# The product of the negated maxima with the block pattern moved from VectorE to GpSimd, with all engine orders and PSUM banks made anew

**Profiler page.** How to read it: one execution, slowest core, us unless ns; L and a number is a source line. 1 busy time by engine, 2 the same in 40 slices (tenths; PEclk the granted TensorE clock), 3 DMA queues, 4 the chain that set the end, 5 groups by cost and what they waited for, 6 DMA issues and landing times. The chain is left out here.

```text
span 173.0 us, 3166 instructions; the slowest of 8 cores (163.7 to 173.0 us)
## 1 busy us (share of the span) xinstructions
PE 142.2 (82%) x1118; PEld 107.8 (62%) x1118; DVE 121.3 (70%) x298; ACT 76.2 (44%) x150; POOL 58.8 (34%) x93
## 2 busy tenths in 40 slices
PE   6669479999999999999999989789798559584370
PEld 6658268555766966978698858546666348362240
DVE  1369999775563954658338829738998877999960
ACT  2462302066736976350263052154597065483202
POOL 8221917970000625001542000397004346430422
PEclk9999998888888888888888888888888757768556
DMA  4798669891000000000000000000000000000001
GB/s 123 179 229 231 130 152 287 241 278 44 0 0 4 2 0 0 0 4 0 0 4 2 2 0 4 0 0 4 0 0 4 2 0 2 0 4 30 0 30 61
DMA packets 11327, 8.87 MB, mean 51 GB/s; under 512 B 1328, under 2 KB 11056, under 8 KB 11312
## 3 DMA queue, kind: packets, MB, share of 16 engines
q1 hardware_dynamic: 10624, 8.28, 18.2%
q10 hardware_dynamic: 688, 0.39, 0.9%
HBM read 8.14 MB, written 0.52 MB: 50 GB/s over the span
## 5 line engine op out<-in xcount | busy, mean ns | idle before, releaser
L446 POOL TENSOR_TENSOR ve<-mv,eps_ln 128x1 f32<-128x1 f32 x12 | 3.3, 271 | 62.4 <-DVE mv L997 39.8
L1497 PEld LDWEIGHTS bank<-v_sb,probT 128*128 128x128 f32 x128 | 17.7, 223 | 1.0 <-ACT probT L665 0.9
L1515 PE MATMUL bank<-wo_w,oT 128*128 128x256 f32 x64 | 18.3, 441 | 0.0
L1497 PE MATMUL bank<-v_sb,probT 128*128 128x65 f32 x128 | 18.1, 305 | 0.0
L1085 DVE SCALAR_TENSOR_TENSOR stage<-bank,conv_sb,stage 128x127 f32<-128x127 f32 x64 | 17.5, 340 | 0.2 <-ACT stage L722 0.2
L951 DVE TRANSPOSE_TENSOR_REDUCE tmax<-bank 128x16 f32<-128x512 f32 x16 | 10.8, 697 | 9.8 <-PE bank L1468 6.3
L1388 PE MATMUL bank<-xt_h,w_h 128*128 128x256 f16 x40 | 11.2, 279 | 5.6 <-DVE xt_l L907 4.1
L1011 DVE TENSOR_TENSOR bank<-bank,maskT 128x512 f32<-128x512 f32 x16 | 10.6, 679 | 7.1 <-PE bank L1573 7.1
L1515 PEld LDWEIGHTS bank<-wo_w,oT 128*128 128x128 f32 x64 | 13.6, 222 | 3.1 <-issue 0.9
L722 ACT ACTIVATE stage<-bank,conv_sb 128x128 f32<-128x128 f32 x32 | 11.8, 469 | 7.0 <-PE bank L1388 4.2
L1650 PE MATMUL bank<-ident,stage 128*128 128x128 f32 x32 | 6.5, 348 | 6.5 <-ACT stage L744 6.0
(11 more groups left out here) (158 smaller groups left out, 332.2 us busy)
## 6 DMA issues: line engine op xcount, KB each, us to landing
stage<-in_w_t SPq DMA_DIRECT2D x2, 1024.0 KB, 11.3
stage<-in_w_qkv SPq DMA_DIRECT2D x8, 128.0 KB, 6.2
wo_w<-in_w_o SPq DMA_DIRECT2D x1, 1024.0 KB, 14.9
stage<-in_w_qkv SPq DMA_DIRECT2D x2, 256.0 KB, 5.0
ct_in<-in_ctx_t SPq DMA_DIRECT2D x2, 256.0 KB, 6.7
x_in<-in_x SPq DMA_DIRECT2D x1, 512.0 KB, 9.4
out<-x_in SPq DMA_DIRECT2D x4, 128.0 KB, 1.7
xt_in<-in_x_t ACTq DMA_DIRECT2D x2, 128.0 KB, 5.1
```

The costliest lines, as they stand in the source:

```text
L1497: last = mm(bank[A_W[b][u]][:, (h - lo) * (DH + 1):(h - lo + 1) * (DH + 1)], probT[:, b % 2, g, i, :], v_sb[:, b, g, :], start=True, stop= ...
L1515: last = mm(bank[A_WO[b]][:, 0:D], oT[:, b % 2, c, :], wo_w[:, c, :], start=(c == 0), stop=(c == OC - 1))
```

**Starting point.**

- Time, median of 3 runs: 167.81 us (167.4 to 168.03)
- Span of the profiled execution, slowest core: 173.0 us
- Spans of the cores: 163.7 to 173.0 us
- Mean granted clock of core 0 and core 5: 0.808 and 0.941
- PE busy: 142.2 us (82%)
- DVE busy: 121.3 us (70%)
- ACT busy: 76.2 us (44%)
- POOL busy: 58.8 us (34%)

**Computes.**

```python
def attn(x, Wq, Wkv, Wo, bo):            # rotary; 16 heads over 4 key/value heads
    dots = einsum('bhid,bhjd->bhij', q, k) * 64 ** -0.5
    return (einsum('bhij,bhjd->bhid', softmax(dots), v)) @ Wo + bo
def xattn(query, ctx, mask, ...):        # 16 heads of 16
    scores = einsum('bhqd,bhkd->bhqk', q, k) / 4 + mask * -1e9
    return (softmax(scores) @ v) @ Wo.T + bo
def ffn(x, w1, conv_w, conv_b, w2):      # bit_linear: 8 bit tokens, ternary weights
    h = bit_linear(x, w1)                # 256 -> 1024
    h = silu(depthwise_conv1d(h) + conv_b)
    return bit_linear(h, w2)             # 1024 -> 256
x = layernorm(x + attn(x, ...))
x = layernorm(x + xattn(x, ctx_1024, mask, ...))
x = layernorm(x + ffn(x, ...))
```

**Patch.**

`a_own_blocks` and `b_own_blocks` are issued by GpSimd (`pool`) in place of VectorE (`dve`), with the same operands. As the maxima are then read by another engine than the one that writes them, `a_negative` and `b_negative` wait until the product two batches earlier is done. The lists of steps of all four compute engines have new orders, every PSUM bank number is new, and so are the waits for free banks. The steps themselves are as before.

```diff
+            def a_own_blocks(b):
+                pool.wait_ge(k_mask, 1)
+                pool.wait_ge(a_nmax, b + 1)
+                wait_from(pool, a_shifted, b - 1)
+                pool.tensor_tensor(shift[:, b % 2, :, :], nmax[...]...broadcast_to([P, 16, 32]),
+                                  block_mask[:, :, :], ALU.mult).then_inc(a_blocks, 1)
...
             def a_negative(b):
                 dve.wait_ge(a_mturned, b + 1)
+                wait_from(dve, a_blocks, b - 1)
                 dve.tensor_reduce(nmax[...], ..., AX.X, ALU.max, negate=True).then_inc(a_nmax, 1)
-
-            def a_own_blocks(b):
-                dve.wait_ge(k_mask, 1)
-                dve.wait_ge(a_nmax, b + 1)
-                wait_from(dve, a_shifted, b - 1)
-                dve.tensor_tensor(shift[...], nmax[...]..., block_mask[:, :, :], ALU.mult).then_inc(a_blocks, 1)
```

The same is done for `b_own_blocks` and `b_negative`. In TensorE's order, old and new from the fourth shift of self attention to the shift of cross batch 2:

```diff
-            a_shift(3)
-            b_scores(0, (a_oT, 7), (b_q, 1))
-            a_project_out(1, 0, (a_exp, 13))
-            a_project_out(1, 1)
-            a_project_out(1, 2)
-            a_project_out(2, 0, (a_exp, 14))
-            a_turn_out(2, 1, (a_exp, 15))
-            a_weigh(2, 2, (a_exp, 16))
-            b_turn_max(0, (a_res, 2))
...
-            b_turn_max(1, (b_q, 3))
-            a_weigh(3, 2, (a_oT, 10))
-            b_shift(1)
-            b_scores(2, (a_o, 12), (b_nmax, 2), (b_exp, 5))
-            a_turn_out(3, 1, (b_exp, 6))
-            a_turn_out(3, 2, (b_exp, 7))
-            b_weigh(1, (b_exp, 8))
-            b_turn_raw(0, (a_oT, 11))
-            a_project_out(3, 1)
-            b_turn_raw(1, (a_oT, 12))
-            a_project_out(3, 2)
-            b_turn_out(0, (b_raw, 2))
-            b_project_out(0, (b_o, 1))
-            b_turn_out(1, (a_res, 4))
-            b_turn_max(2, (b_oT, 1))
-            b_project_out(1, (b_o, 2))
-            a_transpose_x1(3, (b_res, 1))
-            b_shift(2)
+            a_shift(3)
+            a_weigh(2, 1)
+            a_weigh(2, 2, (a_o, 7))
+            b_project_q(0, (a_exp, 15))
+            a_weigh(3, 0, (a_exp, 16))
+            a_weigh(3, 1)
+            b_scores(0, (a_o, 10))
...
+            b_scores(1, (a_o, 12))
+            a_project_out(3, 0, (b_exp, 1))
+            a_transpose_x1(2, (b_exp, 3))
+            a_turn_out(3, 2)
+            a_project_out(3, 1)
+            a_project_out(3, 2)
+            b_project_q(2)
+            b_weigh(0)
+            b_turn_max(1)
+            b_scores(2, (b_raw, 1), (b_nmax, 2))
+            b_shift(1)
+            b_turn_raw(0, (b_exp, 5))
+            b_turn_out(0)
+            b_weigh(1)
+            a_transpose_x1(3)
+            b_project_out(0)
+            b_turn_max(2, (a_x1T, 4))
+            b_turn_raw(1)
+            b_project_q(3, (b_res, 1))
+            b_turn_out(1)
+            b_shift(2)
```

And from the second up projection of feed-forward batch 2 to the end:

```diff
-            c_project_up(2, 1, (c_right, 3))
-            c_project_down(0, (c_bc2, 1))
-            c_spread_scale(1, (b_res, 4))
-            c_transpose_in(3, (c_right, 4))
-            c_turn_h(2, 0, (c_xl, 3))
-            c_project_up(3, 0, (c_amax2, 3))
-            c_project_up(3, 1, (c_amax2, 4))
-            c_turn_h(2, 1, (c_res, 1))
-            c_project_down(1, (c_bc2, 2))
-            c_turn_h(3, 0, (c_right, 5))
-            c_turn_h(3, 1, (c_xl, 4))
-            c_spread_scale(2, (c_amax2, 5))
-            c_spread_scale(3, (c_right, 6))
-            c_project_down(2, (c_right, 7))
-            c_project_down(3, (c_amax2, 6))
+            c_project_up(2, 1)
+            c_spread_scale(0)
+            c_spread_scale(1, (c_bc2, 1))
+            c_transpose_in(3)
+            c_project_up(3, 0)
+            c_project_up(3, 1)
+            c_project_down(0)
+            c_turn_h(2, 0, (c_right, 6))
+            c_turn_h(2, 1)
+            c_turn_h(3, 0, (c_right, 8))
+            c_turn_h(3, 1)
+            c_spread_scale(2)
+            c_project_down(1)
+            c_spread_scale(3)
+            c_project_down(2)
+            c_project_down(3)
```

More of the change, by code:

```diff
@@ L46 @@
 SCALE_VECTOR, SCALE_POOL = ((0, 1), (1, 1), (2, 0), (2, 1), (3, 0), (3, 1)), ((0, 0), (1, 0))
[L49 to L74, removed]
+K_PROJ = (4, 1)
+Q_PROJ = ((5, 1), (3, 7), (6, 5), (3, 4))
+A_V = (4, 4)
+TABLES_T = 2
+MASK_T = 7
+A_S = ((0, 7, 1, 6), (3, 4, 2, 5), (3, 2, 5, 1), (7, 3, 0, 6))
+A_MAXT = (4, 0, 0, 4)
+A_W = ((1, 6, 7), (4, 7, 4), (1, 4, 1), (6, 2, 5))
+A_OT = ((1, 0, 0), (7, 0, 4), (7, 1, 5), (7, 5, 4))
+A_WO = (6, 5, 1, 6)
+A_X1T = (2, 2, 3, 2)
+B_K = (5, 5)
+B_V = (2, 3)
+B_Q = (0, 7, 3, 7)
+B_S = ((6, 4, 3, 0), (1, 7, 5, 2), (4, 0, 3, 6), (7, 5, 4, 1))
+B_MAXT = (2, 0, 2, 3)
+B_W = (4, 5, 3, 5)
+B_RT = (1, 1, 2, 4)
+B_OT = (1, 5, 2, 6)
+B_WO = (7, 2, 3, 4)
+C_X = (6, 6, 6, 5)
+C_UP = ((0, 2), (6, 3), (7, 0), (3, 4))
+C_TH = ((1, 4), (2, 3), (0, 2), (4, 1))
+C_SPREAD = (2, 2, 7, 2)
+C_DOWN = (6, 4, 3, 7)
+W_TOTAL = 4
 def count(per_batch, b, j):
@@ L553, in _ @@
             a_sum(5, 0)
+            a_xbias(0)
             a_sum(5, 1)
-            ternary_clamp(0)
-            ternary_clamp(1)
+            a_xbias(1)
+            a_own_blocks(1)
+            a_xbias(2)
+            a_xbias(3)
+            a_own_blocks(2)
             a_rsd(0)
@@ L562, in _ @@
             x1_bias(1)
+            ternary_clamp(0)
+            ternary_clamp(1)
+            b_own_blocks(0)
             a_rsd(2)
@@ L799, in _ @@
             a_exps(1, 3)
[L800 to L803, removed]
+            a_outT(0, 2)
+            a_outT(1, 0)
+            a_outT(1, 1)
             a_exps(2, 0)
@@ L807, in _ @@
             a_exps(2, 3)
+            ternary_round(0)
+            a_outT(1, 2)
             a_x1s(0)
[L809 to L813, removed]
             a_exps(3, 0)
@@ L817, in _ @@
             a_exps(3, 3)
+            b_queries(0)
+            ternary_round(1)
+            a_outT(2, 0)
             a_outT(2, 1)
+            a_x1s(1)
             a_outT(2, 2)
-            a_x1s(1)
+            a_outT(3, 0)
+            a_outT(3, 1)
+            ternary_shift(0)
+            ternary_shift(1)
+            b_queries(1)
             b_exps(0, 0)
@@ L1212, in _ @@
             a_moments(0)
+            ternary_scale()
+            a_inverse(1, 2)
+            a_divide(1, 2)
             a_col_max(3, 0)
@@ L1240, in _ @@
             a_moments(2)
[L1241 to L1254, removed]
             a_inverse(3, 2)
             a_divide(3, 2)
+            b_mask_scores(1, 0)
+            b_mask_scores(1, 1)
+            b_mask_scores(1, 2)
+            b_mask_scores(1, 3)
+            b_col_max(1, 0)
+            b_col_max(1, 1)
+            b_col_max(1, 2)
+            b_col_max(1, 3)
+            a_residual(3)
+            b_negative(1)
+            a_stats(3)
+            a_moments(3)
             b_mask_scores(2, 0)
             b_mask_scores(2, 1)
+            b_mask_scores(2, 2)
+            b_mask_scores(2, 3)
+            b_inverse(0)
+            b_divide(0)
             b_col_max(2, 0)
-            b_mask_scores(2, 2)
             b_col_max(2, 1)
-            b_inverse(0)
-            b_mask_scores(2, 3)
-            b_divide(0)
             b_col_max(2, 2)
[L1266 to L1269, removed]
             b_col_max(2, 3)
-            a_moments(3)
             b_residual(0)
@@ L1325, in _ @@
             b_moments(3)
+            c_hidden_max(0, 0)
+            c_hidden_max(0, 1)
+            c_hidden_max(1, 0)
+            c_hidden_max(1, 1)
+            c_token_max(3)
+            c_hidden_clip(0)
+            c_hidden_clip(1)
+            c_token_clip(3)
+            c_hidden_scale(0)
+            c_hidden_scale(1)
+            c_token_scale(3)
+            c_left_tap(2, 0)
+            c_scale_h(0, 1)
+            c_right_tap(2, 0)
+            c_inputs_low(3)
+            c_left_tap(2, 1)
             c_round_h(0, 0)
-            c_scale_h(0, 1)
-            c_hidden_max(1, 0)
             c_round_h(0, 1)
-            c_token_max(3)
-            c_hidden_max(1, 1)
-            c_token_clip(3)
-            c_hidden_clip(1)
-            c_token_scale(3)
-            c_hidden_scale(1)
-            c_left_tap(2, 0)
+            c_right_tap(2, 1)
+            c_scale_h(1, 1)
             c_residual(0)
-            c_right_tap(2, 0)
-            c_left_tap(2, 1)
-            c_inputs_low(3)
+            c_left_tap(3, 0)
+            c_left_tap(3, 1)
+            c_right_tap(3, 0)
+            c_right_tap(3, 1)
             c_hidden_max(2, 0)
-            c_right_tap(2, 1)
+            c_hidden_max(2, 1)
             c_stats(0)
+            c_hidden_clip(2)
+            c_hidden_max(3, 0)
+            c_hidden_scale(2)
             c_round_h(1, 0)
             c_moments(0)
-            c_scale_h(1, 1)
-            c_left_tap(3, 0)
             c_round_h(1, 1)
-            c_right_tap(3, 0)
-            c_left_tap(3, 1)
-            c_hidden_max(2, 1)
-            c_right_tap(3, 1)
-            c_hidden_max(3, 0)
-            c_hidden_clip(2)
-            c_residual(1)
```

(83 more changed lines are left out.)

286 lines of the change are left out of this document (110 added, 176 removed).

**After the run.** Run time went down by 5.2%.

| | |
|---|---|
| Time before, median of 4 runs | 167.84 us (167.4 to 168.03) |
| Time after, median of 4 runs | 159.04 us (158.18 to 159.56) |
| Ratio after / before, 95% interval | 0.948 (0.943 to 0.952) |
| Profiled execution of after | 158.63 us, span 156.8 us on core 2 |
| Spans of its cores, granted clock | 153.1 to 156.8 us, 0.916 to 0.932 |

The change takes 8.8 us off, 5.2%. The profiled execution of before that stands above was a disturbed one; what follows compares its core 4, from the undisturbed die (span 165.2 us, PE busy 128.9 us), with core 4 of after (span 156.0 us, PE busy 129.1 us).

A forecast was written before the change was run, and what follows sets the result against it. TensorE was taken to bound the kernel up to about 120 us, VectorE from there; -1.4 + 0.5 + 1.5 + 0.5 = +1.1 us gave 168.9 us, from 164.8 to 173.0 in 8 of 10 cases.

The forecast's parts named there:

- TensorE bounds the kernel up to about 120 us: Whole kernel: TensorE busy 19.9 and 19.8 of 20 us from 60 to 100 us; VectorE leads from 120 us on.
- filler work of self attention is used up ahead of the cross attention: Cross batch 2, scores to maxima: VectorE needs 5.5 us plus a 0.6 division, TensorE has 4.5 us other work; about +1.5 us.
- Six of the eight products are worth nothing: Six of eight 0.69 us products moved off VectorE lie where it had slack; no gain.
- The last two products: Products at 111.8 and 125.9 us, at and in the stretch VectorE sets: at most -1.4 us.
- Each product ends 0.6 us later: Hidden nearly everywhere; behind cross batch 1's maxima, only 1.25 us of scores against about 1.8 of negation and product: +0.5 us.
- The first down projection behind the last up projection: Feed-forward: its residual and statistics, 0.8 us of VectorE, fall into the crowded end: +0.5 us.
- The other side: Earlier up projections and batch tails halve VectorE's 3.6 us idle (130-150 us), beside 1.4 us of products: about 165.3 us; faster 0.38.

**Why the prediction was wrong.**

The kernel was forecast 1.1 us slower, at 168.9 us, and came out 8.8 us faster, at 159.04 us. The main cause is that the new orders close TensorE's gaps in the first 100 us, where TensorE bounds the kernel. Its busy time is the same 129 us before and after; its idle time fell from 14.0 to 7.0 us up to the scores of cross batch 3, from 36.3 to 27.0 us in all (core 4), and the span from 165.2 to 156.0. Parts of the change, each measured against the old kernel on the same chip, share the gain as follows: the new start up to the first self-attention shift, alone in the old kernel, gives 1.8% (164.93 against 167.91 us); all orders and banks, with the product left on VectorE, 2.6% (163.73 against 168.74 us), so the rest of the orders gives about 0.9%; and the product on GpSimd adds about 1.5%, to 4.1% on a second chip. On the first chip the whole was 5.2%. The 1.1% between the two measurements of the same kernel may be the clock, which is not shown alone: in the profile with the smaller gain the granted clock is 0.81 for up to 15 us from 21 us on, where the other has 1.00 on all cores, and the first self shift of each core comes 0.8 to 3.0 us later there. But core 3, which has this stretch in full, ended no later (155.2 and 155.0 us).

- *TensorE bounds the kernel up to about 120 us.* Right, and the most important sentence. But it was read from 60 us on, and nothing ahead of 60 us entered the sum; this is the term that was put at nothing. And it was read on core 0, which ran at a granted clock of 0.81 and shows 19.92 and 19.81 of 20 us busy. At 1.00 (rows of core 4, below this list) it is 18.43 and 18.41, so that even there 1.6 us of each 20 were idle. On core 0 the same work kept TensorE busy for 142.2 us in place of 128.9, and filled such gaps. Ahead of the first scores, core 4 of before has 7.4 us of TensorE idle, 2.8 us of it one gap, with the granted clock about 0.5 for the next 3 us. With two steps of VectorE (the low halves of the second tokens) made early, and nothing else changed, the old kernel took 166.49 against 168.74 us; with the same two late again the new one took 164.47 against 167.91 us, 0.978 of before, where it stood at 0.948 and 0.959 in its own two measurements. This gain was not in the forecast at all, and it was to be seen in the page: the first slices of TensorE's row are 6669479.
- *The orders weigh more, and cost: filler work of self attention is used up ahead of the cross attention, +1.5 us.* This is the step that failed. The stretch did become longer: from the scores to the transposed maxima of cross batch 2 it took 8.90 us in place of 7.96, 0.9 us more, with TensorE idle for 1.9 us in place of 0.5. But TensorE did not wait for the maxima there, as the forecast had it: VectorE had them at 94.72 us and TensorE took them up at 96.42. It waited for exponentials and for the division (0.81 and 1.13 us), and behind these waits the granted clock was 0.50 for 3 us. Above all, the sum counted only the place that filler leaves, and not the place to which it goes. Where TensorE bounds, a matmul that moves costs the same elsewhere, and may fill a gap there. From the scores of cross batch 0 to those of batch 3 it takes 30.9 us in place of 39.1, as work formerly in between was done earlier. Only TensorE's total idle time tells, and from the first self scores to there it fell from 6.6 to 3.2 us.
- *Six of the eight products are worth nothing, as VectorE has slack there.* Wrong for the self-attention products. Slack over 20 us doesn't say whether VectorE is late at one moment: on VectorE the product stands right in front of the division that TensorE's next transposes need, and TensorE waited 0.80 and 0.64 us for the division. Between the first and the third self shift the new kernel took 20.0 to 20.1 us on every core with all products on VectorE, and 18.5 with them on GpSimd.
- *The last two products, on the stretch that VectorE sets, are worth up to 1.4 us.* Not borne out: with all four cross products back on VectorE the new kernel took 0.959 of before, as with them on GpSimd (161.17 and 161.37 us), where the intervals reach 0.6 to 0.8% to either side.
- *Each product ends 0.6 us later, hidden by the new order nearly everywhere, +0.5 us behind the maxima of cross batch 1.* The duration was right (1.27 us on GpSimd), the hiding too: in the trace of the new kernel TensorE waits for no product. The 0.5 us was not paid, as TensorE waited there for ScalarE's copy of the attention output (0.66 us) before the scores of cross batch 2, and by the shift that comes after them the product was done. That hiding is the work of the orders: the products on GpSimd in the old orders made the kernel 9.3 us slower (178.03 against 168.74 us), with 4.5 us of waits at the shifts and a gap of 2.3 us elsewhere, which about 10 us at half the clock followed.
- *The first down projection behind the last up projection costs 0.5 us at the end.* Not borne out and not isolated: from the scores of cross batch 3 to the end it took 55.16 us in place of 57.25. The orders of that part alone were not tried.
- *The other side, 165.3 us, by earlier up projections and less idle time on VectorE from 130 to 150 us.* The two terms named, half of 3.6 us and 1.4 us off 167.8, would give 164.6 and not 165.3. The side was right, the place not: most of the gain, 7.1 of 9.2 us on core 4, lies ahead of 108 us.

The rows of the old kernel at the full clock, core 4, for the stretches that the forecast read on core 0 (length, busy time and operations of TensorE, its weight loads, VectorE, ScalarE and GpSimd, granted clock, DMA):

```profile
60.00:80.00 20.00, 18.43 (x154) 14.07 (x146) 11.73 (x26) 8.73 (x19) 5.87 (x8) 1.00 0.00 1
80.00:100.00 20.00, 18.41 (x229) 15.27 (x225) 13.94 (x29) 8.02 (x18) 2.71 (x4) 1.00 0.01 2
```

In the trace of the new kernel these rows, core 4, show what TensorE still waits for around the cross scores of batch 2 (start, duration, idle time and its end in brackets):

```profile
87.52 1.17 PE L1575 MATMUL bank<-q2T,k2T 32*128 32x128 f32 x32 [0.66 <-ACT o_raw L629]
88.65 1.14 PE L1588 MATMUL bank<-shift,ones 32*128 32x512 f32 x8
90.60 0.63 PE L1610 MATMUL bank<-ident,o_raw 128*128 128x128 f32 x4 [0.81 <-ACT prob2T L720]
92.36 0.69 PE L1617 MATMUL bank<-ident,ct_in 128*128 128x128 f32 x2 [1.13 <-DVE ct_in L1052]
```

The shift at 88.65 us has no wait before it. The exponentials (0.81 us) and the division of the cross attention (1.13 us) do stop TensorE, and that is less than what the gaps of the start had cost. The half clock behind the two waits, 0.50 from 92.6 to 95.6 us, is part of the price.

That the waits for free banks were rewritten had no part in it: with the redundant ones left out of 81 lines the old kernel took 168.59 against 168.74 us, ratio 0.9995 (0.996 to 1.003).

**What to carry to other kernels.**

When all orders change, don't price single places where work is missing. Read the kernel before on a core at the full clock, as a slower TensorE hides its own gaps. Cut both orders at the same milestones, list the idle time of the bounding engine in the kernel before with what ends each gap, from the first microsecond on, and ask which of these gaps the new order closes; count a gap of TensorE with the slower clock behind it (below). An operation that moves to another engine also moves in front of all that stands behind it in that queue: the same move was about 2.4 us of gain in orders made for it (1.5% between two chips) and 9.3 us of loss in the old ones. And a bank is part of the order: two versions of the new start, different in where they end, where one projection stands and which banks are used, took 1.034 and 0.982 of before, and in the slower one TensorE stood for 5.9 us (core 0) or 6.7 us (core 3) before a projection whose bank a rotation still read.

**What the runs showed of the hardware.**

- A gap of 2.8 us of TensorE was followed by 3 us at a granted clock of 0.54, about the level of 1.2 GHz, and one of 2.29 us by about 10 us at 0.50; 24 matmuls took 5.35 us there and 2.79 at the full clock. Two waits of 0.81 and 1.13 us, with 0.63 us of transposes between them, were followed by 3 us at 0.50. If half of the time at the lower level is lost, as the 24 matmuls suggest, the slow clock costs by estimate 1.5 us behind the 2.8, 5 us behind the 2.29 and 1.5 us behind the two short waits: the length of the gap does not tell the price.
- At full load without gaps TensorE's granted clock is about 0.81 for long stretches in some executions, a value between the two levels: for some 15 us from 21 us on in one profile of the new kernel (TensorE busy 14.00 of 14 us from 19 to 33 us), on core 3 at its clearest, with the other cores of that die at the same mean of 0.87 to 0.88 over 15 to 35 us; and from 60 to 100 us on core 0 of before (19.9 and 19.8 of 20 us). Other executions have 1.00 at the same load (19.99 of 20 us). By the Trainium skill, "TensorE: Matmul & The Clock Gate", section "Seeing it yourself", a peak-current limiter takes a whole die to 13/16 of the clock once a third core of it runs dense matmuls, and holds it while the load lasts. The value and the common mean of a die in that profile agree with it; the rest doesn't: in the profile of before, cores 0 and 1 have 0.81 from 60 to 100 us and cores 2 and 3 of the same die 1.00; from 35 to 90 us the cores of the new kernel have 0.99 to 1.00 with TensorE busy for about 54 of 55 us, and the first trace of the new kernel never fell to it in its start.
- VectorE's operations with two inputs in SBUF become slow beside a busy GpSimd: the product took 1.23 us beside a GpSimd addition and 0.69 alone; a low half of the weights 1.39 beside it and 0.89 alone; the low halves of the tokens 0.86 us on average in before and 0.44 in after (core 4). An operation that reads PSUM kept its 0.68 us beside it. The timeline of the new kernel with all products on VectorE, core 3, shows one such pair:

```profile
34.40 2.09 POOL L441 TENSOR_TENSOR x_in<-x_in,bo_t 128x256 f32<-128x256 f32 x3
35.81 1.23 DVE L964 TENSOR_TENSOR shift<-nmax,block_mask 128x512 f32<-128x512 f32 x1
```

By the Trainium skill, "GPSIMD Engine Reference", section "Specifications", GpSimd shares its SBUF interface with VectorE and contends with VectorE's instructions that read two SBUF operands; 1.23 against 0.69 us agrees. The same page of the Trainium skill, section "Engine selection", puts two-input elementwise work on GpSimd at about half of VectorE's speed; 1.27 against 0.69 us, a factor of 1.8, agrees.
